# One copy of x in a three-layer block: TensorE transposes raw x for the first logits, and the norm statistics move ahead of the scatters

## What was changed

The transposed copy of x is no longer loaded (2 MB less to read). TensorE transposes raw x as it does other tiles, eight 128 x 128 transposes per group, into the two `XT` banks; ScalarE copies these into the same `xT`, and the logits go from there into two banks (`PV` and `PG`). The four loads of x stand first in the DMA queue, and the fill comes behind them and the small weight. On GpSimd all four powers stand ahead of the wait for the fill and ahead of all scatters. On VectorE the statistics of the four groups and the first three `norm_bias` stand earlier, with the first two groups' choices between them; the quantising of the weight follows the second group. ScalarE's order is interleaved anew. In the diff, `consts_done`, `expert` and later layers are as before.

```diff
@@ -26,7 +26,7 @@
 ATT_TURN = 12
 
 
-def macaron_block(nc, x, x_T, att_w, bias, weight_T, scale, masks_T, router_T, out):
+def macaron_block(nc, x, att_w, bias, weight_T, scale, masks_T, router_T, out):
     B, S, D = x.shape
     E = masks_T.shape[1]
     TOKENS = B * S
@@ -154,7 +154,8 @@
         O = [psum("O0"), psum("O1")]
         RT = psum("RT")
         W_Q, R_SUM = PJ[0], RT[:, 0:E]
-        XT_LG = [XT[0], XT[1], PJ[1], XT[0]]
+        LT = [PJ[1], PJ[0]]
+
 
         LG = [[O[g % 2][:, 0:J * E] for g in range(GROUPS)],
               [(RT if g < 2 else PJ[0])[:, 0:J * E] for g in range(GROUPS)]]
@@ -165,8 +166,8 @@
 
 
         x_in = sems(*[f"x_in{g}" for g in range(GROUPS)])
-        xT_in = sems(*[f"xT_in{g}" for g in range(GROUPS)])
         r_summed, r_mid_done, w_q_done, lm_scaled = sems("r_summed", "r_mid_done", "w_q_done", "lm_scaled")
+        lt_full, lt_out = sems("lt_full", "lt_out")
         w_in, r_in, b_in, scale_in, att_in = sems("w_in", "r_in", "b_in", "scale_in", "att_in")
         mask_in = sems(*[f"mask_in{c}" for c in range(CHUNKS)])
         fill_done, filled = sems("fill_done", "filled")
@@ -198,8 +199,8 @@
 
 
         F, A = [("F", False)] * 2, [("A", True)] * 2
-        uses = [("R", False)] * GROUPS + [("E", True)] * PAIRS + A
-        XT_EXP = [GROUPS, 0]
+        uses = GROUPS * [("X", False)] * 2 + [("E", True)] * PAIRS + A
+        XT_EXP = [2 * GROUPS, 0]
         XT_ATT, XT_FFN = [XT_EXP[0] + PAIRS], [[], []]
         for i in range(GROUPS + 2):
             if i + 1 < GROUPS:
@@ -280,16 +281,12 @@
                     sp.wait_ge(v["tile_free"], ROUNDS * E + 1)
 
             sp.dma_start(rT[:, :, :], router_T).then_inc(r_in, 16)
+            for g in range(GROUPS):
+                load_x(g)
             sp.dma_start(w_nat[:, :, :], weight_T).then_inc(w_in, 16)
-            for g in range(GROUPS):
-                sp.dma_start(xT[:, g], x_T[:, g]).then_inc(xT_in[g], 16)
-            load_x(0)
-            load_x(1)
             sp.wait_ge(fill_done, 1)
             for c in range(FILLS):
                 sp.dma_start(xs_fill[:, c], w_mask[:, E - CHUNK:E].rearrange("p e k d -> p (e k d)")).then_inc(filled, 16)
-            load_x(2)
-            load_x(3)
             sp.dma_start(bias_in[:, :], bias).then_inc(b_in, 16)
             sp.dma_start(scale_b[:, :], scale.partition_broadcast(P)).then_inc(scale_in, 16)
             for c in range(CHUNKS - 1):
@@ -388,8 +385,8 @@
 
             for g in range(GROUPS):
                 inv_std("F", g, g)
-                if g == 0:
-                    pool.wait_ge(filled, 16 * FILLS)
+            pool.wait_ge(filled, 16 * FILLS)
+            for g in range(GROUPS):
                 scatter(0, g)
             all_sent(0)
             rounds(0)
@@ -523,16 +520,22 @@
                 act.copy(load_hi[:, c, :], load[:, c, :]).then_inc(ld_hi_done, 1)
 
             def copy_logits_T(g):
-                act.wait_ge(xt_full, g + 1)
-                act.copy(lgT[:, g, :], XT_LG[g][0:E, :]).then_inc(xt_out, 1)
-
-            for g in range(3):
-                copy_logits_T(g)
+                act.wait_ge(lt_full, g + 1)
+                act.copy(lgT[:, g, :], LT[g % 2][0:E, :]).then_inc(lt_out, 1)
+
+            copy_T(0, xT[:, 0])
+            copy_T(2, xT[:, 1])
+            copy_logits_T(0)
+            copy_T(4, xT[:, 2])
             normalise_ffn(0, 0)
+            copy_logits_T(1)
+            copy_T(6, xT[:, 3])
+            copy_logits_T(2)
+            normalise_ffn(0, 1)
             copy_logits_T(3)
+            act.wait_ge(lt_out, GROUPS)
             act.wait_ge(quant_done, 1)
             act.copy(W_Q[:, :], w_qT[:, :, :].rearrange("p k o -> p (k o)")).then_inc(w_q_done, 1)
-            normalise_ffn(0, 1)
             normalise_ffn(0, 2)
             test_chunk(0)
             normalise_ffn(0, 3)
@@ -788,23 +791,30 @@
             dve.wait_ge(r_summed, 1)
             dve.scalar_tensor_tensor(out=r_mid[:, :, :], in0=R_SUM.unsqueeze(1).to_broadcast([P, KC, E]), scalar=-1.0 / D,
                                      in1=rT[:, :, :], op0=ALU.mult, op1=ALU.add).then_inc(r_mid_done, 1)
+            dve.wait_ge(consts_done, 3)
+            def norm_x(g):
+                dve.wait_ge(x_in[g], 16)
+                norm_stats("F", g, g, g)
+
+            norm_x(0)
+            norm_x(1)
+            norm_bias("F", 0, 0)
+            norm_x(2)
+            norm_bias("F", 1, 1)
+            choose(0, 0)
+            number(0, 0)
+            norm_x(3)
+            norm_bias("F", 2, 2)
+            choose(0, 1)
+            number(0, 1)
             dve.wait_ge(w_in, 16)
             dve.tensor_scalar(w_qT[:, :, :], w_nat[:, :, :], -THRESH / 2, None, ALU.is_lt).then_inc(low_done, 1)
             dve.wait_ge(low_done, 1)
             dve.scalar_tensor_tensor(out=w_qT[:, :, :], in0=w_nat[:, :, :], scalar=THRESH / 2, in1=w_qT[:, :, :],
                                      op0=ALU.is_gt, op1=ALU.subtract).then_inc(quant_done, 1)
-            dve.wait_ge(consts_done, 3)
-            for g in range(GROUPS):
-                if g == 0:
-                    dve.wait_ge(x_in[0], 16)
-                    norm_stats("F", 0, 0, 0)
+            for g in range(2, GROUPS):
                 choose(0, g)
-                if g > 0:
-                    norm_bias("F", g - 1, g - 1)
                 number(0, g)
-                if g + 1 < GROUPS:
-                    dve.wait_ge(x_in[g + 1], 16)
-                    norm_stats("F", g + 1, g + 1, g + 1)
             norm_bias("F", GROUPS - 1, GROUPS - 1)
             scale_logits()
             dve.wait_ge(b_in, 16)
@@ -887,16 +897,27 @@
                     ins = pe.matmul(R_SUM, ones_f[:, :], rT[:, k, :], start=(k == 0), stop=(k == KC - 1))
                 ins.then_inc(r_summed, 1)
 
+            def transpose_x(g):
+                pe.wait_ge(x_in[g], 16)
+                for h in range(2):
+                    if g > 0:
+                        pe.wait_ge(xt_out, 2 * g + h - 1)
+                    for j in range(2):
+                        for k in range(KC):
+                            at = (j * KC + k) * P
+                            ins = pe.transpose(XT[h][:, at:at + P], xt[:, g * J + 2 * h + j, k * P:(k + 1) * P], ident[:, :])
+                    ins.then_inc(xt_full, 1)
+
             def logits_by_expert(g):
-                pe.wait_ge(xT_in[g], 16)
-                if g == 3:
-                    pe.wait_ge(xt_out, 1)
+                pe.wait_ge(xt_out, 2 * g + 2)
+                if g > 1:
+                    pe.wait_ge(lt_out, g - 1)
                 for k in range(KC):
-                    ins = pe.matmul(XT_LG[g][0:E, :], r_mid[:, k, :], xT[:, g, k, :], start=(k == 0), stop=(k == KC - 1))
-                ins.then_inc(xt_full, 1)
+                    ins = pe.matmul(LT[g % 2][0:E, :], r_mid[:, k, :], xT[:, g, k, :], start=(k == 0), stop=(k == KC - 1))
+                ins.then_inc(lt_full, 1)
 
             def logits_by_token(g):
-                pe.wait_ge(xt_out, g + 1)
+                pe.wait_ge(lt_out, g + 1)
                 if g > 1:
                     pe.wait_ge(lg_read, (J + 1) * (g - 1))
                 for j in range(J):
@@ -958,7 +979,7 @@
                     c = q // HALF
                     pe.wait_ge(xs_in[c % SLOTS], 16 * (CHUNKS // SLOTS * L + c // SLOTS + 1))
                 if q < 2:
-                    pe.wait_ge(xt_out, XT_EXP[0] if L == 0 else u - 1)
+                    pe.wait_ge(xt_out, u - 1)
                 if lo_before(u - 1) > 0:
                     pe.wait_ge(xt_lo, lo_before(u - 1))
                 m = q % RING
@@ -1044,12 +1065,15 @@
 
             pe.wait_ge(ident_done, 1)
             router_sum()
+            transpose_x(0)
+            transpose_x(1)
             pe.wait_ge(r_mid_done, 1)
-            for g in range(GROUPS):
-                logits_by_expert(g)
             pe.wait_ge(below_done, 1)
             pe.wait_ge(consts_done, 3)
             for g in range(GROUPS):
+                logits_by_expert(g)
+                if g + 2 < GROUPS:
+                    transpose_x(g + 2)
                 logits_by_token(g)
                 ranks_before(0, g)
                 ranks(0, g)
@@ -1101,7 +1125,6 @@
     att = np.stack([a["L0_attn_" + name] for name in ("Wg", "Wv", "Wq", "Wo")])
     laid_out = {
         "x": x,
-        "x_T": x.reshape(GROUPS, -1, KC, P).transpose(3, 0, 2, 1),
         "att_w": att.reshape(4, KC, P, att.shape[2]).transpose(2, 0, 1, 3),
         "bias": np.concatenate([a["L0_attn_bg"].reshape(KC, P), a["L0_attn_bq"].reshape(KC, P)]).T,
         "weight_T": by_input(a["L0_ffn_weight"]),
```

## The computation

```python
def ffn(x):                                    # x is layernorm(x)
    logits = einsum('bsd,ed->bse', x, router_w)          # 32 experts
    probs = softmax(logits)
    top1_w, top1_idx = max(probs), argmax(probs)
    w_q = clip(round(weight / 0.5), -1, 1) * scale[:, None]
    out = 0
    for e in range(32):                        # each token keeps its own expert's row
        y = einsum('bsi,oi->bso', x, w_q * expert_masks[e])
        out = where(top1_idx == e, y * top1_w, out)
    return out
x = x + 0.5 * ffn(layernorm(x))
x = x + attn(layernorm(x))                     # gates, decaying memory, projection
x = x + 0.5 * ffn(layernorm(x))
```

## Where the time went without the edit

| what | before |
|---|---|
| median of three runs | 267.05 us |
| the profiled execution | 267.12 us, span 265.3 us |
| busy: PE, PEld, DVE, ACT, POOL | 146.5, 120.5, 165.8, 89.1, 88.4 us |
| DMA traffic | 45.72 MB, about 0.41 MB/us from 13 to 44 us |
| fill of `rows_by_expert` (L290), 4 x 1 MB | issued from 5.36 us, first scatter (L336) at 26.18 us |
| last scatter ends | 58.52 us |
| loads of the rows by expert (L249) | first issued at 60.00 us |
| logits of a group, L895, at the two speeds seen | 3.1 us, then 1.88 us |
| copy of a group's logits (L527) | 0.57 us |
| turning them to tokens (L903) | 0.63 us |
| choice, from L596 to the ranks at L943 (last group) | 35.12 to 36.93 us |
| normalising a group (L424) | 2.07 us |
| statistics of a group (L576, L583, L585) | 1.9 us |

### Its profile

How to read it: one execution, slowest core, us unless ns; L and a number is a source line. 1 busy time by engine, 2 the same in 40 slices (tenths; PEclk the granted TensorE clock), 3 DMA queues, 4 the chain that set the end, 5 groups by cost and what they waited for, 6 DMA issues and landing times. The chain is left out here.

```text
span 265.3 us, 2961 instructions
## 1 busy us (share of the span) xinstructions
PE 146.5 (55%) x910; PEld 120.5 (45%) x910; DVE 165.8 (62%) x419; ACT 89.1 (34%) x151; POOL 88.4 (33%) x93
## 2 busy tenths in 40 slices
PE   2963220002589930189989999766920899920000
PEld 1222110002579930058868887766810899910000
DVE  5077451389798982759998989848340388822332
ACT  1104025399424520236736645332300233400000
POOL 1010754550000006787412232733761000007771
PEclk9985555555599995559999999959555599985555
DMA  6999999528859642232000000200324869542764
GB/s 193 370 426 366 414 427 426 210 79 257 299 173 295 237 168 62 79 99 82 0 0 1 2 0 0 83 1 16 106 79 150 283 190 339 189 158 80 208 196 151
DMA packets 27329, 45.72 MB, mean 172 GB/s; under 512 B 2352, under 2 KB 22960, under 8 KB 25648
## 3 DMA queue, kind: packets, MB, share of 16 engines
q1 hardware_dynamic: 24240, 37.13, 39.6%
q0 software_dynamic: 3072, 8.39, 10.2%
HBM read 26.64 MB, written 18.87 MB: 172 GB/s over the span
## 5 line engine op out<-in xcount | busy, mean ns | idle before, releaser
L340 POOL DMA_INDIRECT ring<-results_by_expert,row x32 | 32.5, 1015 | 90.1 <-issue 90.1
L336 POOL DMA_INDIRECT rows_by_expert<-xf,row x32 | 31.9, 996 | 34.6 <-issue 18.1
L981 PE MATMUL O<-w_exp,load_hi 128*128 128x256 f32 x128 | 37.0, 320 | 5.7 <-DVE load_lo L696 5.5
L968 PE MATMUL XT<-ident,ring 128*128 128x128 f32 x128 | 21.7, 301 | 32.5 <-DMA ring<-rows_by_expert 21.4
L730 DVE SCALAR_TENSOR_TENSOR xt<-ring,half_w,xt 128x256 f32<-128x256 f32 x32 | 17.4, 547 | 28.0 <-DMA ring<-results_by_expert,row 28.0
L475 ACT CAST load_hi<-XT 128x512 fp32r<-128x512 f32 x32 | 18.7, 587 | 45.9 <-PE XT L968 45.9
L981 PE MATMUL O<-w_exp,load_lo 128*128 128x256 f32 x128 | 33.4, 293 | 0.0
L696 DVE TENSOR_TENSOR load_lo<-XT,load_hi 128x512 fp32r<-128x512 f32 x32 | 22.0, 690 | 17.2 <-ACT load_hi L475 16.4
L968 PEld LDWEIGHTS XT<-ident,ring 128*128 128x128 f32 x128 | 16.7, 157 | 32.7 <-DMA ring<-rows_by_expert 21.5
L981 PEld LDWEIGHTS O<-w_exp,load_hi 128*128 128x128 f32 x128 | 26.0, 203 | 10.1 <-DVE load_lo L696 9.7
L981 PEld LDWEIGHTS O<-w_exp,load_lo 128*128 128x128 f32 x128 | 26.1, 204 | 0.0
(11 more groups left out here) (122 smaller groups left out, 312.8 us busy)
## 6 DMA issues: line engine op xcount, KB each, us to landing
w_mask<-in_masks_T SPq DMA_DIRECT2D x8, 1024.0 KB, 18.2
ring<-rows_by_expert SPq DMA_DIRECT2D x16, 512.0 KB, 5.3
results_by_expert<-xf SPq DMA_DIRECT2D x14, 512.0 KB, 3.2
rows_by_expert<-w_mask SPq DMA_DIRECT2D x4, 1024.0 KB, 13.3
ring<-in_x_T SPq DMA_DIRECT2D x4, 512.0 KB, 6.3
xt<-in_x SPq DMA_DIRECT2D x4, 512.0 KB, 13.2
out_x<-xt SPq DMA_DIRECT2D x8, 256.0 KB, 2.7
work<-in_att_w SPq DMA_DIRECT2D x1, 1024.0 KB, 8.8
```

What stands on the lines that cost most here:

```text
L336: pool.indirect_dma_start(xs_dram, bass.IndirectOffsetOnAxis(ap=row[:, t:t + 1], axis=0), xf[:, t, :], None, bounds_check=LAST_ROW, oob_is ...
L340: pool.indirect_dma_start(yt[:, t, :], None, ys_dram, bass.IndirectOffsetOnAxis(ap=row[:, t:t + 1], axis=0), bounds_check=LAST_ROW, oob_is ...
L968: ins = pe.transpose(XT[b][:, at:at + P], xs[:, 2 * m + s, k * P:(k + 1) * P], ident[:, :])
L981: ins = pe.matmul(O[b][:, s * D:(s + 1) * D], part[:, b, (s * KC + k) * P:(s * KC + k + 1) * P], w_exp[:, 2 * q + s, k, :], start=(k == 0 ...
```

## Timing with the edit

The kernel now needs 4.4% less time.

The kernel became faster: 254.62 us (median of four runs, 254.50 to 255.33) against 266.60 us for the kernel before in the same comparison (four runs), a ratio of 0.9558 with a 95% interval of 0.9511 to 0.9605. That is 12.0 us less. The prediction said 258.8 us, 8.2 us less than the 267.05 us measured until then, with 255.0 us as the low end of its range.

What follows compares the result with a forecast made beforehand. VectorE was taken to end last ahead of the first product; with a new serial chain setting the builds' start, the twelve builds come about 8 us earlier and everything after shifts as a block: 258.8 us, range 255.0 to 263.5 us.

Steps and rivals of the forecast that it cites:

- VectorE ends last ahead of the first product: Ahead of the first product: VectorE idles 8.02 us for the last power, then bias, logits and builds release it at 69.35 us.
- the powers would leave its way: GpSimd's queue: powers no longer behind scatters, so builds of w_exp start once VectorE has numbered the last group.
- the builds would start near 43 us: VectorE's builds of w_exp: start from 43 instead of 51.3 us, after a serial chain with the last number near 42 us.
- first choice at 16 to 17 us: Start of the chain: x at about 6 us, two groups of transposes and first logits; first choice no earlier than before.
- three rounds of 6.5 to 8 us: Per group: logits 1.9 to 3.1, copy 0.6, turning 0.6, choice and ranks about 2.4 us, and semaphores; taken nearly long.
- ScalarE would test the second mask chunk by 47 us: ScalarE, right behind normalising the last group: next mask chunk tested by about 47 us; twelve builds before at 54.73, about 8 us earlier.
- the scatters would end near 51 us with their rows just in time: GpSimd's scatters ahead of the first product: end near 51 instead of 58.52 us, their rows back just in time.
- the rest would shift as a block: Everything after the builds: moves earlier together, by the about 8 us gained ahead of it.
- The strongest way to the other side: Sixteen turns: TensorE stays at the lower clock instead of 0.95, costing about 15 us, for 274 us; slower overall had 0.06.

## Review

### Why the prediction was right in its cause and wrong in its size

**The main cause of the measured outcome is GpSimd's queue.** In the kernel before, the fourth group's power, 1.05 us long, stood behind twelve scatters and ran at 49.45 us; VectorE idled 8.02 us for it, and the builds of w_exp, fourteen of them ahead of the first product, could only start at 51.29 us. In the changed kernel the power is done at 19.26 us and the builds start at 36.15 us. Three runs bear it out. With the new order but the second copy of x loaded again the kernel took 258.82 us, 8.0 of the 12 us. With one copy but the old order it took 265.87 us against 266.77 us, a ratio of 0.999 (0.9954 to 1.0027): nothing. With only the fourth power put back behind twelve scatters it took 259.69 us, 5.1 us above the changed kernel, and VectorE idled 5.66 us for the power again; its trace shows 3.0 of these 5.1 us ahead of the first product. The last run parts the last power from all else; the first also keeps VectorE's statistics and the loads of x where the change put them. The second and third power were not put back alone. In the kernel before, each of them stood ahead of its own group's scatters, whose groups started 9.1 to 9.3 us apart (26.18, 35.48, 44.57 and 53.67 us), and the twelfth scatter ended at 49.43 us. With only the last power put back it ended at 39.27 us, 10.2 us earlier, of which 3.3 us are the earlier first scatter (22.93 instead of 26.18 us). The Trainium skill says in "TensorE: Matmul & The Clock Gate", section "Architectural detail: the array is 16× 32×32, not 1× 128×128", that each GpSimd core takes its work strictly first in, first out. The trace agrees: with its input at hand at 17.5 us, the power put back started at 39.29 us, at the end of the twelfth scatter.

**That VectorE ends last ahead of the first product, and that the powers would leave its way:** right. The last bias follows the last row numbers without a wait (35.08 and 35.16 us), and the twelve builds take 13.66 us before and after.

**That the builds would start near 43 us:** this is the step that failed, a term that was sized too large. They started at 36.15 us. The prediction summed a serial chain, first choice at 16 to 17 us, then three rounds of 6.5 to 8 us, to the last number near 42 us. Two parts of it were too long:

- The first choice came at 13.18 us, some 3.3 us earlier than forecast and 3.0 us earlier than in the kernel before (16.22 us), where the prediction had it no earlier. x was there at 5.0 us instead of 6, and sixteen transposes took 3.82 us, as priced. The steps that the prediction named, with a copy and a turning of 0.6 us each, come to 14.2 us at most (6 + 3.94 + 3.1 + 1.2); 16.2 us takes the third group's eight transposes at 1.97 us on top. These took only 1.09 us, as TensorE had become faster after 6.7 us of unbroken work (5.00 to 11.69 us), and ScalarE's copy ran beside them.
- The three rounds took 5.41, 6.50 and 6.96 us (choices start at 13.18, 18.59, 25.09 and 32.05 us), 18.9 us together, where the prediction implies about 22 (from 16.5 us to 42 us, less the 3.2 us that the last choice and its numbers take). The logits took 1.90, 3.09 and 3.62 us, 8.6 us together, so three times the long side of 3.1 us was only 0.7 us too much. The larger error lies in the gaps between the steps. Logits, copy, turning, choice and ranks as the prediction priced them come to 5.5 to 6.7 us, so a round of 6.5 to 8 us leaves 1.0 to 1.3 us for semaphores; measured, the gaps were 0.43, 0.13 and 0.14 us. Choice and ranks up to the next logits took 2.08 to 2.20 us instead of 2.4.

In the kernel with the new order, two copies of x and no transposes, the first choice came at 18.04 us, the rounds took 7.16, 6.96 and 6.42 us, and the last number came at 41.74 us. That my 42 us fits that kernel is luck, as it was added up for another chain. The transposes that I booked as a cost brought the first logits forward (8.75 us, against 13.12 us for the transposed copy loaded behind x) and went with shorter ones (3.01 and 1.90 us for the first two groups, against 3.59 and 3.62 us). This is one part of the 4.2 us by which the single copy helped once the order was right. The other is the rows by expert: with the second copy their loads were issued at 53.57 instead of 49.75 us, which alone would have put the first product near 60.0 us (an estimate: 53.57 us and the 6.47 us from that issue to the first product in the changed kernel), where it came at 60.90 us with two copies and at 56.22 us with one. No run parts the two, and none loads the transposed copy ahead of x, as in the kernel before, where the first logits started at 6.19 us.

**That ScalarE would test the second mask chunk by 47 us and the twelve builds start then:** the same term; they started at 39.94 us.

**That the scatters would end near 51 us with their rows just in time:** the scatters ended at 44.92 us, but the rows were not in time: their loads from DRAM, which wait for all scatters to land, were issued only at 49.75 us, and VectorE, done with its builds at 53.60 us, idled 1.59 us for them. So with 0.35 us more of waiting for ScalarE's test of the mask, 2 of the 15.1 us by which the builds moved were given back at the first product.

**That the rest would shift as a block:** nearly. The first product came 13.1 us earlier, the first row taken back 12.0 us and the end of the span 11.7 us. In the sixteen turns between, TensorE's granted clock was 0.70 over the first 10 us instead of 0.82. The clock alone doesn't account for such losses: the kernel with one copy and the old order needed 33.26 us from the first product to the first take at 0.77, the one with two copies and the new order 31.98 us at 0.76. What makes that 1 us is left open.

**The strongest way to the other side**, a TensorE that stays slow through the turns, did not happen: from the tenth to the twentieth microsecond of the turns the clock was 1.00.

### What to carry to other kernels

Look for a short instruction of an in-order queue that stands behind long ones it has nothing to do with: here 1.05 us of work with its input at hand held back another engine for 8.02 us, and one such instruction put back cost 5.1 of the 12 us gained, where 2 MB less of loads alone were worth nothing measurable. Work that is moved to an engine otherwise waiting at the start need not cost its duration. Price a serial chain by what starts it and from rows of like work, the gaps between its steps among them: 1.0 to 1.3 us a round were left for them here, and 0.1 to 0.4 us were needed. When such a chain is cut, ask what stands next: here the returning rows, for which VectorE idled 1.59 us.

### What the runs showed that was not expected

- The end of a scatter's record isn't its landing. In the changed kernel the last scatter's record ends at 44.92 us, and the wait for all sixteen ends at 49.75 us, 4.8 us later; in the kernel before it was 1.5 us (58.52 to 60.00), with the last power put back and with one copy in the old order also 1.5 us, and with two copies in the new order 2.3 us (51.26 to 53.57). The Trainium skill says so in "Perfetto Trace Analysis", section "DMA Instruction — SWDGE (GPSIMD)": the recorded end is when the last descriptor is made, not when the data has moved. Mask loads kept the DMA engines full here until about 45 us (share 1.02 from 37 to 44 us), and from 46 to 49.75 us they moved 83 GB/s at a share of 0.21, so scatters seem to have piled up behind them; no run took the mask loads away to show it.
- The granted clock in a window doesn't always tell how fast TensorE ran. In the kernel with two copies of x the logits took 3.59 us at 13.12 us, behind 9.43 us of idling, in a window whose granted clock is 1.00, while 1.90 us was seen in the changed kernel at 15.26 us. In the changed kernel eight transposes took 1.9 us at 5.00 us and 1.09 us at 11.69 us, and the window from 0 to 13 us says 1.00. The durations were the better guide.
